# Second self-attention of a two-layer decoder: transposes three turns behind the scores instead of two, probabilities for eight heads instead of six

**Profiler page.** The page is one execution under the profiler, slowest core; times in us unless marked ns, Lnnn a source line. Parts: engine busy times, 40 slices in busy tenths (PEclk is TensorE's granted clock), DMA queues, the critical chain, the costliest instruction groups (busy, mean ns, idle before and its releaser), DMA issues.

```text
span 961.3 us, 17059 instructions
## 1 busy us (share of the span) xinstructions
PE 908.1 (94%) x5572; PEld 734.8 (76%) x5572; DVE 636.3 (66%) x1722; ACT 497.9 (52%) x1710; POOL 356.0 (37%) x285
## 2 busy tenths in 40 slices
PE   4999999999999899999799998799999999989998
PEld 3788888888888788788566665477777767779997
DVE  6678777787776345563266677577676663487887
ACT  3466656656665011233587784267666664533332
POOL 3432242332422001010365586476777754720000
PEclk9999999999999999999999999799999999999999
DMA  4301101111011400610000000000020110000000
GB/s 124 140 31 53 38 30 52 38 52 37 31 30 48 158 1 0 284 33 1 1 2 1 2 1 1 1 1 1 1 89 1 45 45 1 1 1 12 12 11 11
DMA packets 12279, 34.13 MB, mean 36 GB/s; under 512 B 2680, under 2 KB 7800, under 8 KB 11200
## 3 DMA queue, kind: packets, MB, share of 16 engines
q1 hardware_dynamic: 12224, 33.42, 10.0%
HBM read 32.36 MB, written 1.05 MB: 35 GB/s over the span
## 4 chain that ended last, share of the span: by engine, by line
PE 82%; DVE 8%; ACT 4%; POOL 3%; issue 2%; DMA 1%; SPq 1%; DVEq 0%; POOLq 0%; ACTq 0%
PE bank L1815 18%; PE bank L2310 7%; PE bank L2214 6%; PE bank L1928 6%; PE bank L2249 5%; PE bank L2390 3%; PE bank L2273 3%; PE bank L2284 3%; PE bank L2294 3%; PE bank L2262 3%; PE bank L1826 3%; PE bank L1850 3%; PE bank L1838 3%; POOL work L733 2%; PE bank L2049 2%
## 5 line engine op out<-in xcount | busy, mean ns | idle before, releaser
L690 POOL TENSOR_TENSOR norm<-norm,half 128x16 f32<-128x16 f32 x16 | 46.4, 2902 | 189.7 <-DVE norm L895 189.7
L1815 PE MATMUL bank<-W_hi,H_hi 128*128 128x512 f32 x256 | 111.4, 435 | 2.5 <-DVE work L943 1.4
L1815 PE MATMUL bank<-W_hi,H_lo 128*128 128x512 f32 x256 | 102.6, 401 | 0.0
L1815 PE MATMUL bank<-W_lo,H_hi 128*128 128x512 f32 x256 | 101.9, 398 | 0.0
L939 DVE TENSOR_TENSOR work<-bank,work 128x256 f32<-128x256 f32 x128 | 53.9, 421 | 54.8 <-ACT work L1448 48.6
L771 POOL TENSOR_TENSOR work<-work,l_rc 128x512 f32<-128x512 f32 x64 | 65.4, 1044 | 63.2 <-DVE l_rc L1219 63.2
L1448 ACT ACTIVATE work<-bank 128x128 f32<-128x128 f32 x128 | 35.5, 278 | 101.1 <-PE bank L1815 100.8
L1675 ACT ACTIVATE work<-bank,l_nm 128x256 f32<-128x256 f32 x128 | 59.0, 473 | 48.4 <-DVE l_nm L1213 48.0
L733 POOL TENSOR_TENSOR work<-work,a_rc 128x512 f32<-128x512 f32 x64 | 65.3, 1042 | 47.0 <-DVE a_rc L1152 46.6
L1426 ACT ACTIVATE sq_out<-work 128x128 f32<-128x128 f32 x256 | 76.0, 301 | 5.7 <-DVE work L940 5.7
L1213 DVE TENSOR_REDUCE l_nm<-bank 128x2 f32<-128x512 f32 x64 | 41.2, 686 | 46.6 <-PE bank L2262 46.6
(11 more groups left out here) (250 smaller groups left out, 2561.5 us busy)
## 6 DMA issues: line engine op xcount, KB each, us to landing
HN<-in_w_head SPq DMA_DIRECT2D x15, 512.0 KB, 3.2
work<-in_qkv_b SPq DMA_DIRECT2D x16, 192.0 KB, 3.1
o_w<-in_o_w SPq DMA_DIRECT2D x1, 2048.0 KB, 7.9
big<-in_wq SPq DMA_DIRECT2D x1, 2048.0 KB, 11.6
o_w<-in_wo_T SPq DMA_DIRECT2D x1, 2048.0 KB, 16.6
big<-in_e_gu SPq DMA_DIRECT2D x1, 2048.0 KB, 7.6
work<-in_wkc SPq DMA_DIRECT2D x1, 1536.0 KB, 7.7
big<-in_qr_T SPq DMA_DIRECT2D x1, 1536.0 KB, 6.3
```

The source lines that it names most:

```text
L690: nc.gpsimd.tensor_tensor(norm[:, 1, :], norm[:, 0, :], half[:, :], ALU.pow).then_inc(ss_pow, 1)
L1815: ins = mm(PJ[t % 3][:, :], x_part[:, k, cols], w_part[:, j, k, :], start=(k == 0 and m == 0), stop=(k == KT - 1 and m == 2))
```

**Starting point.**

- time, median of 3 runs: 966.05 us (964.31 to 966.35)
- profiled execution: its time, its span: 963.29 us, 961.3 us
- granted TensorE clock, mean of the span: 0.988
- busy over the span: TensorE, its weight loads: 908.1 us (94%), 734.8 us (76%)
- VectorE, ScalarE, GpSimd: 636.3 us (66%), 497.9 us (52%), 356.0 us (37%)
- scores of this stage, first to last start: 471.8 to 581.9 us
- transposes of this stage, first to last start: 479.4 to 590.0 us

**Computes.**

```python
def _L1_attn_ref(hidden_states, Wqkv_w, Wqkv_b, out_w, out_b):
    b, s, d = hidden_states.shape                     # 4, 256, 256
    qkv = hidden_states @ Wqkv_w.T + Wqkv_b
    qkv = qkv.reshape(b, s, 3, H, HD)                 # H = 16 heads of HD = 16
    q, k, v = (qkv[:, :, 0], qkv[:, :, 1], qkv[:, :, 2])
    scores = jnp.einsum('bthd,bshd->bhts', q, k) * softmax_scale
    attn = jax.nn.softmax(scores, axis=-1)
    ctx = jnp.einsum('bhts,bshd->bthd', attn, v)
    return ctx.reshape(b, s, d) @ out_w.T + out_b
...
x = x + _L0_attn_ref(_layernorm(x), ...)
x = x + _L0_xattn_ref(_layernorm(x), ...)
x = x + _L0_ffn_ref(_layernorm(x), ...)
x = x + _L1_attn_ref(_layernorm(x), ...)              # the step that is changed
x = x + _L1_xattn_ref(_layernorm(x), ...)
x = x + _L1_ffn_ref(_layernorm(x), ...)
```

**Change tried.** The transposes and their copies run three turns behind the scores, not two. The ring of probabilities, with its maxima, sums and reciprocals, holds eight heads. It reaches further into the buffer `work`, so the second buffer of keys moves into `o_w`. The four parts of the next sequence's projection go into turns 0, 2, 3 and 4; the values are multiplied in odd turns; the output projection moves from turn 4 to turn 5; and ScalarE's copies of the context move by one turn. The loop is one turn longer on all engines but GpSimd.

```diff
@@ -32,7 +32,10 @@
 HM = P // D1
 PAIRS = H1 // 2
 ALL = PAIRS * B
-OUT_AT = 4
+OUT_AT = 5
+BEHIND = 3
+RING = 8
+PROJECTED = (0, 2, 3, 4)
 LN_AT = 7
 
 H2, K2, Q2, R2 = 16, 128, 192, 64
@@ -342,18 +345,19 @@
         a_par = sb("a_par", [P, 2])
         aob_row = sb("aob_row", [P, D])
         a_q = work[:, 0:1024].rearrange("p (j m t) -> p j m t", j=2, m=KT)
-        a_k = [work[:, at:at + 1024].rearrange("p (o m t) -> p o m t", o=2, m=KT) for at in (1024, 7744)]
+        a_k = [work[:, 1024:2048].rearrange("p (o m t) -> p o m t", o=2, m=KT),
+               o_w[:, H0 // 2:H0 // 2 + 4, :].rearrange("p (o m) t -> p o m t", o=2)]
         a_vT = work[:, 2048:2560].rearrange("p (m t) -> p m t", m=KT)
 
         a_v = [work[:, at:at + 1024].rearrange("p (l n c) -> p l n c", l=TB, n=H1) for at in (2560, 3616)]
         a_vd = [[work[:, at + n * 256:at + n * 256 + 288].rearrange("p (o c) -> p o c", o=2)[:, :, 0:P]
                  .rearrange("p o (g c) -> p o g c", g=4)[:, :, :, 0:D1] for n in range(TB * KT)] for at in (2560, 3616)]
-        a_p = work[:, 4672:7744].rearrange("p (n t s) -> p n t s", n=6, t=TB)
+        a_p = work[:, 4672:4672 + RING * TB * S].rearrange("p (n t s) -> p n t s", n=RING, t=TB)
         a_cT = HN[:, TB:2 * TB, :]
         a_pT = big[:, 8192:12288].rearrange("p (n l t) -> p n l t", n=8, l=TB)
-        a_nm = sb("a_nm", [P, 6, TB])
-        a_sum = sb("a_sum", [P, 6, TB])
-        a_rc = sb("a_rc", [P, 6, TB])
+        a_nm = sb("a_nm", [P, RING, TB])
+        a_sum = sb("a_sum", [P, RING, TB])
+        a_rc = sb("a_rc", [P, RING, TB])
         AS = [b[:, :].rearrange("p (t s) -> p t s", t=TB) for b in (bank[2], bank[3], bank[0], bank[6])]
         AT = [b[:, :].rearrange("p (l t) -> p l t", l=TB) for b in bank[4:6]]
         AC = bank[7][:, :].rearrange("p (m t) -> p m t", m=KT)
...
@@ -1145,16 +1149,16 @@
                 for n in (2 * K, 2 * K + 1):
                     if K < ALL:
                         v.wait_ge(as_mm, n + 1)
-                        nc.vector.tensor_reduce(a_nm[:, n % 6, :], AS[n % 4], AX_X, ALU.max, negate=True).then_inc(as_nm, 1)
+                        nc.vector.tensor_reduce(a_nm[:, n % RING, :], AS[n % 4], AX_X, ALU.max, negate=True).then_inc(as_nm, 1)
                     if 1 <= K <= ALL and n == 2 * K:
-                        two = slice((2 * K - 2) % 6, (2 * K - 2) % 6 + 2)
+                        two = slice((2 * K - 2) % RING, (2 * K - 2) % RING + 2)
                         v.wait_ge(as_exp, 2 * K)
                         nc.vector.reciprocal(a_rc[:, two, :], a_sum[:, two, :]).then_inc(as_rc, 1)
-                if b < B - 1 and k == 3:
+                if b < B - 1 and k == 4:
                     value_rows(b + 1)
-                if 2 <= K <= ALL + 1:
-                    v.wait_ge(at_mm, 2 * (K - 2) + 2)
-                    nc.vector.tensor_copy(a_pT[:, 2 * ((K - 2) % 4) + 1], AT[1]).then_inc(at_od, 1)
+                if BEHIND <= K < ALL + BEHIND:
+                    v.wait_ge(at_mm, 2 * (K - BEHIND) + 2)
+                    nc.vector.tensor_copy(a_pT[:, 2 * ((K - BEHIND) % 4) + 1], AT[1]).then_inc(at_od, 1)
                 if 1 <= b < B and k == OUT_AT:
                     attend_self(b - 1)
                     ln_stats(4, b - 1, 0)
@@ -1170,7 +1174,7 @@
                 v.sem_inc(ao_read, 1)
 
             value_rows(0)
-            for K in range(ALL + 2):
+            for K in range(ALL + BEHIND):
                 if K == PAIRS:
                     v.wait_ge(x_bias, 2)
                 attend_rows(K)
@@ -1621,22 +1625,22 @@
             def attend_exps(K):
 
                 b, k = divmod(K, PAIRS)
-                if 2 <= K <= ALL + 1:
-                    act.wait_ge(at_mm, 2 * (K - 2) + 1)
-                    nc.scalar.copy(a_pT[:, 2 * ((K - 2) % 4)], AT[0]).then_inc(at_ev, 1)
+                if BEHIND <= K < ALL + BEHIND:
+                    act.wait_ge(at_mm, 2 * (K - BEHIND) + 1)
+                    nc.scalar.copy(a_pT[:, 2 * ((K - BEHIND) % 4)], AT[0]).then_inc(at_ev, 1)
                 for n in (2 * K, 2 * K + 1):
                     if K < ALL:
                         act.wait_ge(as_nm, n + 1)
                         for t in range(TB):
-                            ins = nc.scalar.activation(a_p[:, n % 6, t, :], AS[n % 4][:, t, :], ACT.Exp,
-                                                       bias=a_nm[:, n % 6, t:t + 1], accum_out=a_sum[:, n % 6, t:t + 1])
+                            ins = nc.scalar.activation(a_p[:, n % RING, t, :], AS[n % 4][:, t, :], ACT.Exp,
+                                                       bias=a_nm[:, n % RING, t:t + 1], accum_out=a_sum[:, n % RING, t:t + 1])
                         ins.then_inc(as_exp, 1)
-                    if n == 2 * K and b and k == 3:
+                    if n == 2 * K and b and k == 4:
                         context_columns(b - 1, 1)
-                    if n == 2 * K and k == 7:
-                        context_columns(b, 0)
-                if b < B - 1 and k < 3:
-                    next_columns(b + 1, k)
+                    if n == 2 * K and b and k == 0:
+                        context_columns(b - 1, 0)
+                if b < B - 1 and k in PROJECTED[0:3]:
+                    next_columns(b + 1, PROJECTED.index(k))
                 if 1 <= b < B and k == LN_AT:
                     latent_columns(b - 1, bank[1])
                 if A_AT <= K < A_AT + 4:
@@ -2215,26 +2219,26 @@
                                  start=(k == 0 and m == 0), stop=(k == KT - 1 and m == 2))
                 ins.then_inc(lb_mm, 1)
 
-            for K in range(ALL + 3):
+            for K in range(ALL + BEHIND + 1):
                 b, k = divmod(K, PAIRS)
                 if K < ALL:
                     pair_scores(K)
-                if 2 <= K <= ALL + 1:
-                    pair_turn(K - 2)
-                if b < B - 1 and k < 4:
-                    project(b + 1, k)
+                if BEHIND <= K < ALL + BEHIND:
+                    pair_turn(K - BEHIND)
+                if b < B - 1 and k in PROJECTED:
+                    project(b + 1, PROJECTED.index(k))
                 if 1 <= b < B and k == OUT_AT:
                     pe.wait_ge(av_ok, min(b + 2, B))
                     project_out(b - 1, AB)
                 if 1 <= b < B and k == LN_AT:
                     pe.wait_ge(ao_read, b)
                     ln_turn(4, b - 1, bank[1], 0, 0)
-                if K >= 4 and K % 2 == 0:
-                    quad_values(K // 2 - 2)
+                if K >= BEHIND + 2 and (K - BEHIND) % 2 == 0:
+                    quad_values((K - BEHIND) // 2 - 1)
                 if K == ALL:
                     pe.wait_ge(as_exp, H1 * B)
                     latent_tile(0, 0)
-                if K == ALL + 1:
+                if K == ALL + 2:
                     pe.wait_ge(ln_ht, ln_before(4, B - 2) + 1)
                     latent_tile(0, 1)
             project_out(B - 1, AB_last)
```

More of the change, by code:

```diff
@@ L732, in normalise @@
                 for n in (2 * K, 2 * K + 1):
-                    nc.gpsimd.tensor_tensor(a_p[:, n % 6], a_p[:, n % 6],
-                                            a_rc[:, n % 6, :].unsqueeze(2).broadcast_to([P, TB, S]), ALU.mult).then_inc(ap_ok, 1)
+                    nc.gpsimd.tensor_tensor(a_p[:, n % RING], a_p[:, n % RING],
+                                            a_rc[:, n % RING, :].unsqueeze(2).broadcast_to([P, TB, S]), ALU.mult).then_inc(ap_ok, 1)
             def latent_input_lo(b):
@@ L2171, in pair_turn @@
                         for t in range(TB):
-                            ins = nc.tensor.transpose(AT[i][:, l, t * P:t * P + P], a_p[:, n % 6, t, l * P:l * P + P], ident[:, :])
+                            ins = nc.tensor.transpose(AT[i][:, l, t * P:t * P + P], a_p[:, n % RING, t, l * P:l * P + P], ident[:, :])
                     ins.then_inc(at_mm, 1)
```

**Effect.** New time over old: 0.996, so close to no change.

The changed kernel took 960.28 us, median of 13 runs (957.61 to 965.91), against 965.66 us for the kernel before in 13 runs (961.54 to 966.90): a ratio of 0.996, 95% interval 0.9946 to 0.9975. The ratio is taken over all runs; the two medians alone would give 0.9944. So the gain is some 3.9 us by the one and 5.4 us by the other.

A forecast was written before the change was run, and what follows sets the result against it. In the stage's 122.00 us TensorE, busy 114.71 us, was taken to set the pace, though not alone; 4.2 us of GpSimd waits plus about 1 us in the drain, less 0.7 us, made net -4.5 us: 961.5 us, range 957.5 to 966.0.

The forecast's parts named there:

- TensorE's idle time, 7.3 us of the stage, is about all that reordering can win: In the stage, TensorE is busy 114.71 of 122.00 us; the idle 7.3 us is about all that reordering can win.
- The path from scores to scaled probabilities is some 6.5 us of latency; two turns cover it only on average, three even in light turns: Scores, maxima, exponentials and scalings take some 6.5 us; two turns of about 3.7 us fall short in light turns, three suffice.
- Spreading the projections evens out TensorE's load as well: Values in odd turns and projections in turns 0, 2, 3 and 4 even out TensorE's load; no size given.
- 4.2 of 4.7 us taken from the waits for GpSimd: Transposes waiting for GpSimd's scaling cost the matmuls 4.7 us; the change takes away 4.2 us.
- About 1 us of idle time taken from the drain: In the drain, one turn longer but filled with transposes that existed before, about 1 us of remaining idle goes.
- 0.7 us given back, at the value projection behind the key copies: The key projection's copies now stand right ahead of the value projection, which gives back 0.7 us.
- The last batch gains least: The last batch, without projections, gains least, as GpSimd is at 20.87 of 25.00 us there.

**Why the prediction was right, and where its sum was not.**

The prediction was 961.5 us, a gain of 4.5 us, and the kernel took 960.28 us, 0.996 of before (some 3.9 us; 5.4 us by the two medians). The main cause of the gain is the one it named. A turn is the work on one pair of heads; TensorE's transposes of the probabilities now run three turns behind the scores and not two, and they no longer wait for GpSimd's scaling of the probabilities. Those waits were 4.7 us on the matmuls before and none after, and the stage, from the first score to the start of the last output projection, fell from 121.35 to 118.70 us. That the wait for the scaling is the cause, and not the order as such, is supported by a run that kept the old order and depth and let GpSimd scale only half of the probabilities: the stage fell to 115.87 us and the time to 0.9937 of before. That run also let VectorE go sooner, whose layer norm stood still while GpSimd scaled, so the 5.5 us are not the scaling's latency alone.

Point by point:

- *TensorE's idle time, 7.3 us of the stage, is about all that reordering can win.* This step failed. The idle time went from 7.29 to only 7.09 us; the gain of 2.65 us lies in the busy time, which fell from 114.06 to 111.61 us for the same matmuls. Matmuls still draining count as busy and hide part of each hold-up: in one turn the eight transposes took 1.58 us from their start to the next start before, as two blocks of four with GpSimd's pace between them, and 1.03 us as one block after. Of these 0.55 us the profile booked 0.33 us as a wait and the rest as busy. The Trainium skill warns of the busy share as a measure ("Perfetto Trace Analysis", section "Identifying the Most-Contended Engine": it is no good measure of how close a kernel is to its roofline, because pipelined instructions look smaller in the trace). This trace agrees that it misleads, though here it made the engine look busier than its work: 2.45 us of busy time went with no work taken away.
- *The path from scores to scaled probabilities is some 6.5 us of latency; two turns cover it only on average, three even in light turns.* The conclusion held: with the depth alone, and the projections in their old turns 0, 1 and 2, the matmuls' waits for GpSimd were gone and the time was 0.9971 of before (0.9951 to 0.9992). The path was mis-sized. In the trace of the kernel before it took 6.5 to 9.8 us over the 32 pairs, 7.9 in the median, from the first score to the end of the second scaling, where two turns took 5.2 to 9.2 us. It is not latency alone: on VectorE the reciprocals of a pair stand behind the first row maxima of the next pair, so GpSimd can't scale a pair before the next one has its scores.
- *Spreading the projections evens out TensorE's load as well.* It gained nothing. With the spreading alone, at the old depth, the waits for GpSimd were 6.3 us and the time 1.0009 of before (0.9995 to 1.0023). An even load did not help TensorE while the chain it waits for was longer than its two turns.
- *4.2 of 4.7 us taken from the waits for GpSimd.* As waits, all 4.7 went.
- *About 1 us of idle time taken from the drain, the turns behind the last score.* It did not come: TensorE was idle there for 2.0 us before (12.03 - 10.01) and 2.1 us after (13.99 - 11.86).
- *0.7 us given back, at the value projection behind the key copies.* Right in the net, for another reason. At that place TensorE waited 1.5 us after and 0.2 before, once, in the first sequence, where ScalarE still had the exponentials of turn 2 to do; other projections waited less, and all of them together went from 1.0 to 1.7 us.
- *What moving the output projection gives back.* The prediction had no term for it, and it was the largest: 3.3 us of waits ahead of the layer norm's transposes. The output projection moved from turn 4 to 5, and with it VectorE's layer norm, while the transposes stayed in turn 7, so VectorE and GpSimd had two turns for the layer norm in place of three, and TensorE waited 0.98, 0.98 and 1.33 us. No run put the output projection back, so that cause is argued; with the same two turns and the old depth the waits were 1.3 us. A second cause shows in the trace: a short operation of the layer norm stood for 0.89 us, in place of 0.16, until GpSimd's scaling ended.
- *Can that be had back by order on TensorE?* Not by moving those transposes alone. Behind the values of the same turn they waited 0.3 us, and the stage still took 118.69 us: the layer norm stands ahead of the next row maxima in VectorE's own order, ScalarE waits 1.05 us for these, and in the last sequence TensorE waited for ScalarE and VectorE instead. Whether moving the layer norm on VectorE as well would bring it was not tried.
- *The last batch gains least.* Wrong. The first three sequences gained 0.76, 0.62 and 0.60 us, and the last one with the drain 0.67 us, from the differences of turn starts. Inside the last sequence TensorE was 2.6 us faster to turn 31, and the drain, which holds one more turn of transposes and values, 2.0 us longer.

That the sum came close is luck. It had 4.5 us of idle time going, and 0.2 us went; 2.45 us of busy time, which it did not count on, went instead. In idle time 4.7 us came off and about as much came back: 3.3 us at the layer norm's transposes, 0.7 us at the projections, the rest in short waits. The stage accounts for 2.65 us of the 3.9 us by which 0.996 stands below 1, and that much is inside the interval (2.4 to 5.2 us). The rest is open. The candidate is the clock behind the stage: from the last output projection to the first matmul on the latents four traces with two turns of distance took 20.7 to 22.0 us, with the granted clock down to 0.50 (the 1.2 GHz level), and three of four with three turns took 19.0 us at 1.00. Against it, the mean clock over many runs was 0.986 in both kernels.

**What to carry to other kernels.**

When an engine works in program order on stages that hand over to each other, measure the path from producing an item to consuming it in the trace, with what stands ahead of it in the order of every engine on the way, add up what the engine does between the two, and make that distance long enough for the lightest stretch, not for the mean; here evening out the stretches did not replace it. The wait rows do not hold the whole price of a hold-up: compare the busy time of the same work, or start to next start of the same block, too. A deeper distance moves everything that hung on the old turn numbers: check each hand-over that stayed (here the layer norm behind the output projection) for the turns it lost. Before moving work to close a new wait, look at what the other engines do in it: a wait can be the shadow of an order on another engine, or of an engine that holds up another.

**What the runs showed of the hardware.**

- Short operations of VectorE stood until a running one of GpSimd ended. Four operations of the layer norm on 128x2 elements (L849, L857, L859 and L860 in the changed kernel) took 0.14 to 0.19 us or else 0.89 us and more; in the eight traces, in the stage and right behind it, 44 of them took the longer time, and every one ended within 0.03 us of the end of an operation on GpSimd. Of the short ones, those that ran beside an operation of GpSimd had begun within 0.03 us of its start. VectorE's row maxima, which read PSUM, took 674 ns in the mean with the whole scaling and 675 ns with half of it. Behind the stage this stands right ahead of the 2.92 us that TensorE waits for the layer norm; the changed kernel's rows:

```profile
602.22 2.39 POOL L767 TENSOR_TENSOR work<-work 128x1024 f32<-128x1024 f32 x1 [1.30 <-DVE work L1201]
602.36 2.26 DVE L859 TENSOR_TENSOR ln_t<-ln_t,ln_var 128x2 f32<-128x2 f32 x1
```

- GpSimd's scaling with a broadcast operand took 1042 ns for 512 float32 a row and 612 ns for 256: by these two sizes 1.68 ns an element ((1042 - 612) / 256) and some 0.18 us beside it (estimate). Halving an operation did not halve its time.
- The granted clock fell in different places from execution to execution of the same kernel. Behind the stage, the kernel before ran six matmuls of the latent query (L2249) at 0.50 of the clock in 604 to 608 us, the level of 1.2 GHz, after TensorE had waited 1.41 and 2.88 us; in the changed kernel, after waits of 1.41 and 2.92 us, the clock stayed at 1.00 (2.4 GHz) and the same six (L2253) took 2.74 us, not 5.26. TensorE's timeline of the kernel before:

```profile
603.87 1.09 PE L1785 MATMUL bank<-ident,HN 128*128 128x128 f32 x4 [2.88 <-DVE HN L859]
604.75 5.26 PE L2249 MATMUL bank<-work,Gw 128*128 128x512 f32 x6
```

And of the changed kernel:

```profile
606.76 0.63 PE L1789 MATMUL bank<-ident,HN 128*128 128x128 f32 x4 [2.92 <-DVE HN L863]
607.22 2.74 PE L2253 MATMUL bank<-work,Gw 128*128 128x512 f32 x6
```

- With the clock at 1.00 the starts of turns 8, 16, 24 and 31 repeated to 0.02 us in the two traces of the kernel before, and to 0.32 us in those of the change. For a change of some tenths of a per cent, the stretch between two marks in the stage says more than the span.
